# Latent attention with its values taken by query, three rotating score slots, and two diagonal blocks in one exponential

## What was changed

- The value product is turned round: the tile `pt` (128 keys by 128 queries) is the stationary operand and the values of one head with a column of ones (65 columns) move. The accumulator is query by feature, in banks 4 and 5 (two blocks of 128 queries each). A full unit has 8 such matmuls in place of 2 of 512 columns.
- The division is done by VectorE from PSUM in two halves per chunk (reciprocal, then a multiply). The copy, the two logarithms, the exponential and GpSimd's multiply are gone.
- Banks 0 and 1, 2 and 3, 6 and 7 form three slots, which score units and projections take in turn. The projections come two whole ones at a time into one slot. The value product comes four units behind the scores (`LAG`), and there are 10 `pt` tiles for 6.
- The last diagonal block (128 queries) is written into the unused columns of the second one, so a chunk has one unit less.
- The result is stored token by token, and is loaded for the output projection by four transposing DMAs per chunk where there was one plain DMA.

```diff
@@ -63,11 +63,10 @@
...
             todo += [("V", c, 0), ("V", c, 1)]
-    units = sum(4 * c + 4 for c in range(NC)) - 8
+    units = sum(4 * c + 3 for c in range(NC)) - 8
     sides = {}
-    for i, unit in enumerate(todo):
-        for half in range(2):
-            sides.setdefault(4 + (2 * i + half) * units // (2 * len(todo)), []).append(unit + (half,))
+    for i in range(0, len(todo), 2):
+        sides[4 + i * units // len(todo)] = todo[i:i + 2]
     return sides
@@ -127,7 +126,7 @@
...
-    return [(p, c, u, 4 * c + 4) for p in range(NP) for c in range(NC) for u in range(4 * c + 4)]
+    return [(p, c, u, 4 * c + 3) for p in range(NP) for c in range(NC) for u in range(4 * c + 3)]
@@ -249,14 +248,13 @@
...
-        lnd = put("lnd", 512, F32)
+        reca = [put("reca%d" % i, 4, F32) for i in range(2)]
...
-        pt = [put("pt%d" % i, 1024, BF16) for i in range(6)]
-        accs = [put("accs%d" % i, 1024, F32) for i in range(2)]
+        pt = [put("pt%d" % i, 1024, BF16) for i in range(10)]
@@ -378,7 +376,15 @@
...
         GP = G // NP
-        LAG = 3
+        LAG = 4
+        AHEAD = 1
+        SLOT, SIDE, turn = [], {}, 0
+        for g in range(G):
+            SLOT.append((0, 2, 6)[turn % 3])
+            turn += 1
+            if g % GP in SIDES[A2U[g][0]]:
+                SIDE[g] = (0, 2, 6)[turn % 3]
+                turn += 1
 
@@ -485,15 +491,10 @@
...
                     e.wait_ge(sem["o_ps"], 8 * (k1 * NC + c1 + 1))
-                if k:
-                    for t in range(4):
-                        e.dma_start_transpose(
-                            out=att[a][:].rearrange("p (r j) -> p r j", r=8)[:, :, t * 128:t * 128 + 128],
-                            in_=aD2[c * 512 + t * 128:c * 512 + t * 128 + 128, :]).then_inc(sem["att_ld%d" % a], 16)
-                else:
-                    e.dma_start(out=att[a][:].rearrange("p (r j) -> p r j", r=8),
-                                in_=src[:, :, c * 512:c * 512 + 512].rearrange("r p j -> p r j")
-                                ).then_inc(sem["att_ld%d" % a], 16)
+                for t in range(4):
+                    e.dma_start_transpose(
+                        out=att[a][:].rearrange("p (r j) -> p r j", r=8)[:, :, t * 128:t * 128 + 128],
+                        in_=src[c * 512 + t * 128:c * 512 + t * 128 + 128, :]).then_inc(sem["att_ld%d" % a], 16)
 
@@ -562,8 +563,9 @@
...
                 p, c = divmod(n, NC)
-                e.wait_ge(sem["atn_sb"], 2 * (n + 1))
-                e.dma_start(out=aD[p, :, c * 512:c * 512 + 512], in_=atn[n % 2][:]
+                e.wait_ge(sem["acc_sb"], 2 * (n + 1))
+                e.dma_start(out=aD[c * 512:c * 512 + 512, p * 128:p * 128 + 128].rearrange("(t q) f -> q t f", t=4),
+                            in_=atn[n % 2][:].rearrange("p (t f) -> p t f", t=4)
                             ).then_inc(sem["atn_st%d" % (n % 2)], 16)
@@ -738,33 +740,18 @@
...
                             e.wait_ge(sem["kr_cp1"], 64)
-                    if g >= 2:
-                        e.wait_ge(sem["ex_sb"], g - 1)
+                    for name, count in busy.get(SLOT[g], []):
+                        e.wait_ge(sem[name], count)
+                    busy[SLOT[g]] = [("ex_sb", g + 1)]
                     o = max(0, u - 4 * c) * 128
                     for h in range(2):
-                        ins = e.matmul(bank((g % 2) * 2 + h, o, 512), KB[s][h][:, u * 128:u * 128 + 128],
-                                       QB[s][h][:, c * 512 + o:c * 512 + 512], start=True, stop=True)
+                        b = SLOT[g] + h
+                        ins = e.matmul(bank(b, o, 512), KB[s][h][:, u * 128:u * 128 + 128],
+                                       QB[s][h][:, c * 512 + o:c * 512 + 512], start=True, stop=(u != 4 * c + 1))
+                        if u == 4 * c + 1:
+                            ins = e.matmul(bank(b, 0, 128), KB[s][h][:, (u + 2) * 128:(u + 2) * 128 + 128],
+                                           QB[s][h][:, c * 512 + 384:c * 512 + 512], start=False, stop=True)
                     ins.then_inc(sem["sc_ps"], 1)
-                    for kind, cc, i, half in SIDES[p].get(g % GP, []):
-                        b = 6 + side % 2
-                        side += half
-                        if half == 0:
-                            take(b)
-                        if kind == "K":
-                            ins = keys(b, p + 1, cc, (half,))
-                            if half:
-                                ins.then_inc(sem["k_ps"], 1)
-                                drained[b] = ("k_sb", p * NC + cc + 1)
-                        elif kind == "Q":
-                            ins = queries(b, 2 * (p + 1) + i, cc, (half,))
-                            if half:
-                                ins.then_inc(sem["q_ps"], 1)
-                                drained[b] = ("q_sb", 2 * (p * NC + cc) + i + 1)
-                        else:
-                            ins = vals(b, (p + 1) // 2, cc, i, (half,))
-                            if half:
-                                ins.then_inc(sem["v_ps"], 1)
-                                drained[b] = ("v_sb", 2 * (p // 2 * NC + cc) + i + 1)
                 if g >= LAG:
@@ -774,15 +761,38 @@
...
                             e.wait_ge(sem["v_sb"], 2 * ((p // 2 - 1) * NC + c + 1))
-                        if n:
-                            e.wait_ge(sem["acc_sb"], n)
-                    o = max(0, u - 4 * c) * 128
                     vo = u * 384 + (p % 2) * 192
-                    for h in range(2):
-                        ins = e.matmul(bank(4 + h, o, 512), VB[p // 2 % 2][:, vo + h * 64:vo + h * 64 + 128],
-                                       pt[(g - LAG) % 6][:, h * 512 + o:h * 512 + 512],
-                                       start=(u == 0), stop=(u == nk - 1))
+                    parts = [(t, t, vo) for t in range(max(0, u - 4 * c), 4)]
+                    if u == 4 * c + 1:
+                        parts.append((3, 0, vo + 2 * 384))
+                    for t, col, vk in parts:
+                        if u == 0 and n and t % 2 == 0:
+                            e.wait_ge(sem["acc_sb"], 2 * n - 1 + t // 2)
+                        for h in range(2):
+                            o = t % 2 * 132 + h * 65
+                            ins = e.matmul(bank(4 + t // 2, o, o + 65),
+                                           pt[(g - LAG) % 10][:, h * 512 + col * 128:h * 512 + col * 128 + 128],
+                                           VB[p // 2 % 2][:, vk + h * 127:vk + h * 127 + 65],
+                                           start=(u == 0 and t % 2 == 0 and h == 0),
+                                           stop=(h == 1 and ((t == 1 and u == 4 * c + 1)
+                                                             or (t == 3 and u == 4 * c + 2))))
                     ins.then_inc(sem["pv_ps"], 1)
+                if g in SIDE:
+                    p = A2U[g][0]
+                    for name, count in busy[SIDE[g]]:
+                        e.wait_ge(sem[name], count)
+                    busy[SIDE[g]] = []
+                    for b, (kind, cc, i) in enumerate(SIDES[p][g % GP]):
+                        b += SIDE[g]
+                        if kind == "K":
+                            keys(b, p + 1, cc).then_inc(sem["k_ps"], 1)
+                            busy[SIDE[g]].append(("k_sb", p * NC + cc + 1))
+                        elif kind == "Q":
+                            queries(b, 2 * (p + 1) + i, cc).then_inc(sem["q_ps"], 1)
+                            busy[SIDE[g]].append(("q_sb", 2 * (p * NC + cc) + i + 1))
+                        else:
+                            vals(b, (p + 1) // 2, cc, i).then_inc(sem["v_ps"], 1)
+                            busy[SIDE[g]].append(("v_sb", 2 * (p // 2 * NC + cc) + i + 1))
 
@@ -987,28 +997,17 @@
...
 
-            for g in range(G + LAG + 2):
+            for g in range(G):
                 if g < G:
                     p, c, u, nk = A2U[g]
-                    o = max(0, u - 4 * c) * 128
+                    o = 256 if u == 4 * c + 2 else 0
                     e.wait_ge(sem["sc_ps"], g + 1)
-                    if g >= 6:
-                        e.wait_ge(sem["pv_ps"], g - 5)
-                    e.activation(out=pt[g % 6][:].rearrange("p (h j) -> p h j", h=2)[:, :, o:512],
-                                 in_=psum[:, (g % 2) * 1024:(g % 2) * 1024 + 1024]
+                    if g >= 10:
+                        e.wait_ge(sem["pv_ps"], g - 9)
+                    e.activation(out=pt[g % 10][:].rearrange("p (h j) -> p h j", h=2)[:, :, o:512],
+                                 in_=psum[:, SLOT[g] * 512:SLOT[g] * 512 + 1024]
                                  .rearrange("p (h j) -> p h j", h=2)[:, :, o:512],
                                  func=AF.Exp, scale=SCL_MLA).then_inc(sem["ex_sb"], 1)
-                if g - LAG - 1 in ENDS:
-                    n = ENDS[g - LAG - 1]
```

(77 more changed lines are left out.)

## The program it belongs to

```python
c_q = x @ W_DQ;  c_kv = x @ W_DKV                       # latents of 256
Q = concat([c_q @ W_UQ, rope(c_q @ W_QR)])              # 16 heads, 64 + 32
K = concat([c_kv @ W_UK, rope(x @ W_KR) for every head])
V = c_kv @ W_UV                                         # 16 heads, 64
scores = clip(einsum('bhqd,bhkd->bhqk', Q, K), -80, 80)
weights = softmax(where(causal, scores, -inf) / sqrt(96))
attn = einsum('bhqk,bhkd->bhqd', weights, V)            # S = 4096
return merge_heads(attn) @ W_O
```

## The kernel as it stood

| of the kernel before | |
|---|---|
| time, median of 3 runs | 2719.6 us (2718.1 to 2750.8) |
| the profiled execution: its own time | 2714.1 us |
| the profiled execution: span of the slowest core | 2712.6 us |
| TensorE / ScalarE / VectorE / GpSimd busy over the span | 2469.0 / 1976.7 / 1680.5 / 638.5 us |
| latent attention, 160 to 1392 us: exponentials of scores (L997) busy | 1038.9 us |
| 160 to 1400 us: both logarithms (L1006, L1007) and the reciprocal's exponential (L1010) | 40.3, 40.3, 40.4 us |
| 160 to 1400 us: score matmuls (L745) and value matmuls (L782) of 512 columns | 1915 and 1918 |
| 160 to 1400 us: projections of the next pair | 111 + 224 matmuls of 512 columns, 192 of 256 |
| 160 to 1400 us: copy of the accumulators (L1223), 64 of them | 78.4 us |
| 160 to 1400 us: TensorE idle at the value matmuls until that copy | 46.0 us |
| 160 to 1400 us: weight loads of the value matmuls (L782), mean length of one | 97 ns |
| sliding-window stage: reciprocal (L1326) and multiply (L1331) of half a chunk, mean | 178 and 425 ns |
| granted TensorE clock in 160 to 1320 us | 0.99 to 1.00 of full speed |

### One profiled run, no edit

One profiled execution on the slowest core, in us unless ns is written; L12 is line 12 of the kernel. 1 busy time (PEld: TensorE's weight loads), 2 busy tenths in 40 slices (PEclk: granted clock), 3 DMA queues, 4 the chain that ended last, 5 costly groups with the idle time before them and its releaser, 6 DMA issues.

```text
span 2712.6 us, 49110 instructions; the slowest of 8 cores (2700.2 to 2712.6 us)
## 1 busy us (share of the span) xinstructions
PE 2469.0 (91%) x13040; PEld 1092.9 (40%) x13040; DVE 1680.5 (62%) x4049; ACT 1976.7 (73%) x2708; POOL 638.5 (24%) x671
## 2 busy tenths in 40 slices
PE   5879889898988889888879999999999997899999
PEld 2433343333433334333324444444444443344443
DVE  5756676667666676666554757646777778345343
ACT  3579999999999999999954444547877885444545
POOL 3311111101011110112123423411111113444341
PEclk9999999999999999999999999999999998899999
DMA  9310000000000000005416554556788799734642
GB/s 229 106 25 7 9 7 7 9 7 10 5 9 9 7 9 5 11 7 95 122 32 122 154 163 143 155 142 102 143 143 142 145 157 170 148 101 117 156 113 90
DMA packets 400820, 225.94 MB, mean 83 GB/s; under 512 B 336560, under 2 KB 370224, under 8 KB 400432
## 3 DMA queue, kind: packets, MB, share of 16 engines
q1 hardware_dynamic: 394224, 200.78, 31.5%
q0 software_dynamic: 6336, 22.02, 4.9%
HBM read 99.80 MB, written 58.72 MB: 58 GB/s over the span
## 4 chain that ended last, share of the span: by engine, by line
PE 71%; ACT 12%; DVE 5%; issue 5%; DMA 3%; SPq 1%; POOL 1%; ACTq 0%; DVEq 0%; POOLq 0%
PE psum L745 13%; PE psum L782 12%; ACT pt L997 10%; PE psum L888 8%; PE psum L801 7%; PE psum L832 7%; PE psum L822 7%; PE psum L883 4%; PE psum L909 2%; PE psum L811 2%; PE psum L695 2%; PE psum L844 2%; DVE accs L1223 2%; PE psum L934 1%; DMA xa<-x 1%
## 5 line engine op out<-in xcount | busy, mean ns | idle before, releaser
L997 ACT ACTIVATE pt<-psum 128x1024 bf16<-128x1024 f32 (+3 forms) x1152 | 1042.5, 951 | 74.2 <-PE psum L745 62.3
L745 PE MATMUL psum<-QB,KB 128*128 128x512 bf16 (+3 forms) x2304 | 648.1, 363 | 89.4 <-ACT pt L997 78.4
L782 PE MATMUL psum<-pt,VB 128*128 128x512 bf16 (+3 forms) x2304 | 646.1, 362 | 63.8 <-DVE accs L1223 46.0
L1208 DVE TENSOR_SCALAR pt<-pt 128x1024 bf16<-128x1024 bf16 x896 | 421.9, 483 | 356.9 <-ACT pt L997 354.8
L1026 ACT ACTIVATE hid<-psum,b_s 128x512 bf16<-128x512 f32 x512 | 352.5, 689 | 357.1 <-PE psum L822 351.8
L1410 POOL TENSOR_TENSOR atn<-accs,lnd 64x512 bf16<-64x512 f32 x128 | 165.6, 1293 | 1072.6 <-ACT lnd L1010 1049.2
L745 PEld LDWEIGHTS psum<-QB,KB 128*128 128x128 bf16 x2304 | 182.9, 97 | 424.8 <-issue 348.0
L1097 ACT ACTIVATE pq<-psum,nmx 128x384 bf16<-128x384 f32 (+2 forms) x512 | 270.6, 571 | 110.1 <-DVE nmx L1317 105.7
L1317 DVE CUSTOM_DVE_ANT_0 psum<-psum,swab_s 128x384 f32<-128x384 f32 (+2 forms) x512 | 270.3, 570 | 128.7 <-PE psum L909 81.6
L782 PEld LDWEIGHTS psum<-pt,VB 128*128 128x128 bf16 x2304 | 216.3, 97 | 312.4 <-issue 113.6
L822 PE MATMUL psum<-pl,W_v 128*128 128x512 bf16 x1024 | 305.1, 380 | 2.2 <-DVE pl L1266 2.2
(11 more groups left out here) (107 smaller groups left out, 2758.6 us busy)
## 6 DMA issues: line engine op xcount, KB each, us to landing
xa<-x SPq DMA_DIRECT2D x32, 512.0 KB, 9.2
xr<-x SPq DMA_DIRECT2D x32, 512.0 KB, 9.5
x2D<-xr SPq DMA_DIRECT2D x32, 512.0 KB, 2.8
out<-xr SPq DMA_DIRECT2D x32, 512.0 KB, 2.6
xr<-x2D SPq DMA_DIRECT2D x28, 512.0 KB, 6.2
aD<-atn SPq DMA_DIRECT2D x64, 128.0 KB, 2.2
att<-aD SPq DMA_DIRECT2D x8, 1024.0 KB, 8.3
xnD<-xb SPq DMA_DIRECT2D x32, 256.0 KB, 2.1
```

Of the source, the lines that this page charges most:

```text
L745: ins = e.matmul(bank((g % 2) * 2 + h, o, 512), KB[s][h][:, u * 128:u * 128 + 128], QB[s][h][:, c * 512 + o:c * 512 + 512], start=True, st ...
L782: ins = e.matmul(bank(4 + h, o, 512), VB[p // 2 % 2][:, vo + h * 64:vo + h * 64 + 128], pt[(g - LAG) % 6][:, h * 512 + o:h * 512 + 512], s ...
L997: e.activation(out=pt[g % 6][:].rearrange("p (h j) -> p h j", h=2)[:, :, o:512], in_=psum[:, (g % 2) * 1024:(g % 2) * 1024 + 1024] .rearra ...
L1208: e.tensor_scalar(out=pg, in0=pg, scalar1=P_HI, scalar2=P_LO, op0=ALU.min, op1=ALU.max).then_inc(sem["pt_rdy"], 1)
```

## On the chip

The edit saved 5.5% of the run time.

The changed kernel takes 0.9445 of the time of the kernel before, with a 95% interval of 0.9403 to 0.9486. On the 2719.6 us of before that is 2569 us, 151 us less. The forecast was 2561 us with 2530 to 2610 us, so the time lies in its range. The profiled execution took 2570.5 us, its slowest core 2568.5 us. Runs in which one half of the chip was held at a lower clock are left out of every comparison here.

What follows compares the result with a forecast made beforehand. The prediction took ScalarE to bound the latent attention: 121 us of removed work, 12 us from merged blocks and some 32 us of idle time make 165 us; 2719.6 - 165 + 6 = 2561 us, range 2530 to 2610 us.

Steps and rivals of the forecast that it cites:

- ScalarE sets the pace: Latent attention: ScalarE bounds it, so dropping the reciprocals' exponential and two logarithms saves their 121 us.
- TensorE's shorter unit: Latent attention: a full TensorE unit costs 0.80 us for 0.86 us, staying under ScalarE's pace of about 0.98 us.
- Half of ScalarE's idle time: Latent attention: some 32 of 63.3 us idle ahead of exponentials go, through no accumulator copy and a third slot.
- VectorE's work: Latent attention: VectorE loses 78 us of copies and gains about as much, some 0.6 us per half chunk.
- The merged diagonal block: Latent attention: exponential blocks of 768 and 256 columns become 64 full ones, about 63 us, saving 12 us.
- Later stages: Transposing loads after the latent attention cost a few microseconds; with waits from bursts of two projections, 6 us lost.
- The slower rival: Latent attention: small matmuls cost 0.097 us each, TensorE needs some 1360 us, kernel near 2850 us; chance 0.02 for slower.

## Review

### Why the prediction came out, and where its steps failed

The main cause of the gain is that both engines that alternate in the latent attention got less to do, TensorE for its product with the values and ScalarE by the division it no longer makes. A kernel that kept the change's two lighter loads but went back to two score slots and half projections took 0.9494 of the time of before. When both old loads were put back into that kernel, it took 0.9900. The lighter loads are thus 0.9900 - 0.9494 = 4.1% of the time, 110 of the 151 us. The third slot with whole projections adds 13 us on top, a difference that the intervals do not settle, and 27 us (18 to 36 us by the interval) belong to the rest: the merged diagonal block, the division in halves without a copy, without GpSimd, and the later value product, less what the later stages lost. These 27 us were not divided further. The split depends on the order of the steps. With three slots kept, both old loads put back gave 0.9722, so that the lighter loads count 75 us and the third slot, taken away after that, 48 us. The lighter loads are the largest part either way.

Step by step:

- **"ScalarE sets the pace", and taking 121 us from it gives 121 us. This step failed.** Leaving those three operations out of the kernel before gave 50 us, and putting them back into the changed kernel cost 51 us. ScalarE's idle time took up the rest: in the kernel before it rose from 63.3 to 132.3 us when the work was taken away. The cause could be read beforehand. The forecast took 0.976 us as an exponential's own cost. It is 0.92 us when its scores are ready, 1.02 us when they are not, so the average already held waits. TensorE's unit was 0.86 us, and 1.08 us with half a projection, which is over ScalarE's pace.
- **TensorE's shorter unit was priced at nothing, as long as it stayed under ScalarE's. This step failed too.** It was sized at 0.80 us for 0.86 us, and is 0.68 us: the eight matmuls of 65 columns take 0.25 us, not 0.37 us. The 0.37 us was scaled up from groups of six in the sliding-window stage, which took 0.28 us up to a matmul of another shape; why they take longer there is open. Issuing six of eight value matmuls twice, which puts 0.18 us per unit back on TensorE and nothing on ScalarE, cost 42 us.
- **Half of ScalarE's idle time, 32 us, would go.** It rose from 63.3 to 76.8 us. What fell is the hidden wait: the busy time per full exponential is 0.976 us before and 0.949 us after, which over 1021 of them is 27 us. A new stop of 13 us, shown below, is in the 76.8 us. The reason given, that the copy of the accumulators no longer stands before the next chunk's values, did not hold either: TensorE stood still for 46.0 us until that copy, and now stands for 70.0 us until the divisions, 13 us of it in the new stop.
- **VectorE's work was expected to stay level.** It did: the reciprocals and multiplies of the division take 22.8 + 54.4 = 77.2 us, the copies took 78.4 us.
- **The merged diagonal block, 12 us.** Not tried alone; it lies within the 27 us.
- **Later stages, counted together with bursts at 6 us.** They grew by 17 us. With plain loads in place of the transposing ones the kernel was 10 us faster, though the two intervals overlap, and the feed-forward stage fell from 417.8 to 409.4 us, which is its length before (409.0 us). The other part is in the sliding-window stage of two cores, 14 and 19 us, and three others had 3 us or less. On those two cores TensorE stood at transposing loads of the softmax weights, for 4.0, 6.6 and 2.3 us on one and 4.6 and 3.8 us on the other; the three others, and the same five cores of the kernel before, have no such stop of over 2 us. Why these loads came late is open. The longest stop, on core 1:

```profile
2107.53 0.49 PE L944 MATMUL psum<-VR,PT 128*128 128x65 bf16 x6 [6.59 <-DMA PT<-pq]
```

- **The slower rival, that small matmuls lose their pitch.** At 0.25 us for eight, one is 31 ns from start to start, though each brings a new stationary tile whose load lasts 97 ns in the trace. The loads overlap: near 1094.7 us they too start 31 ns apart, each 28 ns ahead of its matmul, so that three are under way at a time.

The time came out close because the errors cancel. The sum had 165 us for the attention, measured are 168.5 us; ScalarE's relief was counted 71 us too high, and TensorE's share and the third slot, which was counted only as part of the idle time, filled that. A right sum by wrong terms: had the change left TensorE's product as it was, the same reasoning would have promised 121 us and more, where the kernel with only ScalarE's relief gave 50 us.

The new stop. VectorE, TensorE and ScalarE of the kernel after in the last pair of heads:

```profile
1096.55 0.59 PE L749 MATMUL psum<-QB,KB 128*128 128x512 bf16 x2 [0.20 <-ACT pt L1007]
1109.44 0.42 DVE L1192 TENSOR_TENSOR atn<-psum,reca 128x256 bf16<-128x256 f32 x1 [13.32 <-DMA aD<-atn]
...
1110.01 0.38 PE L773 MATMUL psum<-VB,pt 128*128 128x65 bf16 x4 [12.86 <-DVE atn L1192]
...
1111.15 1.04 PE L749 MATMUL psum<-QB,KB 128*128 128x512 bf16 x2
1111.99 0.65 PE L773 MATMUL psum<-VB,pt 128*128 128x65 bf16 x8
1112.35 1.02 ACT L1007 ACTIVATE pt<-psum 128x1024 bf16<-128x1024 f32 x1 [13.19 <-PE psum L749]
```

The store of a chunk is slow while the feed-forward's weights load (the DMA engines are busy throughout 1097 to 1125 us, for 0.38 of the time in 1080 to 1096 us), and only two output tiles exist. In the kernel before GpSimd met the same slow stores and waited 18.5 us at one of them, but it had nothing else to do and two copies of the accumulators stood ahead of it. The division now sits on VectorE, so the wait goes on to TensorE and to ScalarE. This is read from the traces; a kernel with more output tiles was not run. The rows also show TensorE at half speed right after standing still for 12.9 us: two score matmuls take 0.84 us to the next kind (1111.99 - 1111.15) where they took 0.43 us. The granted clock is 0.50 of full in 1110 to 1116 us, the lower level of 1.2 GHz, and was 1.00 in 1080 to 1096 us.

### What to carry to other kernels

When two engines hand blocks to each other, compare the distance from start to start on both, in units with and without side work, before calling one of them the pacer; an average of busy time hides waits once instructions overlap. Check a term by its twin: what a relief of one engine gives alone, and what its load costs when put back after the change. When work moves from an engine with slack to one in the loop, its waits move too, so look up what the old engine waited for.

### What the runs showed of the hardware

Matmuls of 65 columns, each with its own 128x128 stationary tile, run at 31 ns from start to start beside score matmuls of 512 columns at 0.21 us each.

VectorE's clip of `pt` was slowed by GpSimd. VectorE and GpSimd of the kernel before:

```profile
719.45 2.67 POOL L1410 TENSOR_TENSOR atn<-accs,lnd 64x512 bf16<-64x512 f32 x2 [22.46 <-ACT lnd L1010]
720.26 0.73 DVE L1208 TENSOR_SCALAR pt<-pt 128x1024 bf16<-128x1024 bf16 x1 [2.01 <-ACT pt L997]
...
721.17 1.22 DVE L1208 TENSOR_SCALAR pt<-pt 128x1024 bf16<-128x1024 bf16 x1 [0.19 <-ACT pt L997]
```

The clip takes 0.43 us as a rule (median 427 ns), and here 0.73 and 1.22 us beside GpSimd's two multiplies. With GpSimd out of the division the mean fell from 483 to 424 ns and the longest from 1490 to 598 ns. The Trainium skill, "SBUF — State Buffer", section "Who interferes with whom", states that VectorE's two-port modes, which a tensor_scalar can enter, and GpSimd exclude each other for a whole instruction; the trace agrees, as the clip that began at 721.17 us ended at 722.39 us, 0.27 us after GpSimd's pair, and the one before it ended 0.29 us after the first multiply of the pair (720.70 us). Of the 896 clips in the latent attention 103 took over 0.52 us, and 102 of these ended 0.28 or 0.29 us after one of GpSimd's multiplies. What this is worth by itself was not measured. It lies in the 27 us.
